# Attention over eight heads on one core: moving two projection items to odd steps, and a VectorE maximum ahead of a reciprocal

**Profiler page.** One profiled execution on the slowest core, in us unless ns is written; L12 is line 12 of the kernel. 1 busy time (PEld: TensorE's weight loads), 2 busy tenths in 40 slices (PEclk: granted clock), 3 DMA queues, 4 the chain that ended last, 5 costly groups with the idle time before them and its releaser, 6 DMA issues. The chain is left out here.

```text
span 3434.5 us, 59026 instructions
## 1 busy us (share of the span) xinstructions
PE 3369.2 (98%) x22656; PEld 3045.6 (89%) x22656; DVE 2064.8 (60%) x3485; ACT 1832.9 (53%) x3537; POOL 1096.3 (32%) x1044
## 2 busy tenths in 40 slices
PE   8999999999999999999999999999999999999999
PEld 5998898898898898899889889889998999989998
DVE  3786687587488488578668758743443434434333
ACT  2786588488488488578658848822222222222221
POOL 2345245245245244434524524512020220202200
PEclk9999999999999999999999999999999999999999
DMA  9333432533532533524343253331121211112101
GB/s 346 92 106 100 130 97 76 158 87 87 160 87 77 151 97 83 156 79 108 101 126 100 76 159 83 93 111 51 61 74 38 74 50 62 57 55 74 50 25 38
DMA packets 203191, 329.08 MB, mean 96 GB/s; under 512 B 23584, under 2 KB 154784, under 8 KB 200864
## 3 DMA queue, kind: packets, MB, share of 16 engines
q1 hardware_dynamic: 202912, 325.30, 31.8%
HBM read 178.41 MB, written 46.14 MB: 65 GB/s over the span
## 5 line engine op out<-in xcount | busy, mean ns | idle before, releaser
L1178 POOL TENSOR_SCALAR probs<-probs,inverse 128x1024 f32<-128x1024 f32 x512 | 575.5, 1125 | 1140.8 <-DVE inverse L1093 1140.8
L1097 DVE TENSOR_TENSOR pt_lo<-turn,pt_hi 128x512 fp32r<-128x512 f32 x1024 | 700.5, 685 | 72.6 <-ACT pt_hi L992 51.9
L984 ACT ACTIVATE probs<-slot,neg_max 128x1024 f32<-128x1024 f32 x512 | 569.6, 1113 | 206.5 <-DVE neg_max L1087 206.5
L992 ACT ACTIVATE pt_hi<-turn 128x512 fp32r<-128x512 f32 x1024 | 610.0, 596 | 127.7 <-PE turn L854 112.3
L854 PE MATMUL turn<-tables,probs 128*128 128x128 f32 x4096 | 619.4, 274 | 35.4 <-POOL probs L1178 19.3
L1087 DVE TENSOR_REDUCE neg_max<-slot 128x1 f32<-128x1024 f32 x512 | 619.1, 1211 | 1.2
L854 PEld LDWEIGHTS turn<-tables,probs 128*128 128x128 f32 x4096 | 485.3, 141 | 122.4 <-POOL probs L1178 28.2
L870 PE MATMUL mix<-pt_hi,vt 128*128 128x256 f32 x2048 | 494.1, 323 | 3.8 <-DVE pt_lo L1097 2.8
L870 PE MATMUL mix<-pt_lo,vt 128*128 128x256 f32 x2048 | 410.4, 281 | 0.0
L1690 POOL TENSOR_SCALAR probs<-probs,inverse 128x1024 f32<-128x1024 f32 x64 | 71.6, 1119 | 922.5 <-DVE inverse L1609 922.5
L870 PEld LDWEIGHTS mix<-pt_hi,vt 128*128 128x128 f32 x2048 | 309.3, 191 | 7.1 <-DVE pt_lo L1097 4.4
(11 more groups left out here) (160 smaller groups left out, 6765.5 us busy)
## 6 DMA issues: line engine op xcount, KB each, us to landing
q_both<-stage SPq DMA_DIRECT2D x496, 128.0 KB, 2.4
x_in<-x SPq DMA_DIRECT2D x88, 512.0 KB, 4.4
w_b<-w_split_dram SPq DMA_DIRECT2D x64, 512.0 KB, 4.2
w_a<-w_split_dram SPq DMA_DIRECT2D x64, 512.0 KB, 4.7
k_both<-stage SPq DMA_DIRECT2D x256, 64.0 KB, 2.0
x_in<-x SPq DMA_DIRECT2D x64, 256.0 KB, 4.0
probs<-x SPq DMA_DIRECT2D x32, 512.0 KB, 5.1
x<-probs SPq DMA_DIRECT2D x32, 512.0 KB, 5.5
```

The costliest lines, as they stand in the source:

```text
L984: nc.scalar.activation(probs[:, k, :], slot[:, r.slot(("S", i, e)), :], ACT.Exp, bias=neg_max[:, k:k + 1], accum_out=total[:, k:k + 1]).th ...
L992: nc.scalar.activation(pt_hi[:, a], turn[:, a % 2], ACT.Copy).then_inc(turn_hi, 1)
L1097: nc.vector.tensor_tensor(pt_lo[:, a], turn[:, a % 2], f(pt_hi[:, a]), ALU.subtract).then_inc(turn_lo, 1)
L1178: nc.gpsimd.tensor_scalar(probs[:, k, :], probs[:, k, :], inverse[:, k:k + 1], 1.0, ALU.mult, ALU.mult).then_inc(probs_ready, 1)
```

**Timings so far.**

| quantity | before |
|---|---|
| median of 3 executions | 3438.24 us (3438.15 to 3438.86) |
| profiled execution | 3436.35 us, its span 3434.5 us |
| TensorE busy | 3369.2 us, 98% of the span |
| VectorE busy | 2064.8 us, 60% |
| ScalarE busy | 1832.9 us, 53% |
| GpSimd busy | 1096.3 us, 32% |
| mean granted clock of TensorE | 0.997 of full speed |
| stretch 100 to 2080 us: TensorE busy | 1947.48 of 1980 us |

**Computes.**

```python
# B, C, H, W = 8, 512, 32, 32; N_HEAD = 8; hd = 64
n = _group_norm(x, gn_w, gn_b)
qkv = jnp.einsum('dc,bchw->bdhw', qkv_w, n).reshape(B, N_HEAD, 3 * hd, H, W)
q, k, v = jnp.split(qkv, 3, axis=2)
attn = jnp.einsum('bnchw,bncyx->bnhwyx', q, k) * scale
attn = jax.nn.softmax(attn.reshape(B, N_HEAD, H, W, H * W), axis=-1)
o = jnp.einsum('bnhwyx,bncyx->bnchw', attn, v).reshape(B, C, H, W)
x = jnp.einsum('dc,bchw->bdhw', out_w, o) + out_b[None, :, None, None] + x
```

**Change tried.** Two things are changed in the first layer. The table BESIDE says which item is projected in step t of a pair: (0, n) is item n of the pair itself, (1, n) one of the next pair. Item Q+2 goes from t=2 to t=1 and LATE from t=4 to t=3; K+1 and K+2 of the next pair go from t=1 and 3 to t=2 and 4. In the last pair, where the items of a next pair fall away, this means that steps 25 and 27 have an item and steps 24, 26 and 28 have none; before, steps 26 and 28 had one and steps 24, 25 and 27 had none. Second, in odd steps VectorE takes the maximum of head 0 of the step's own tile ahead of the reciprocal of head 1 of the tile before; in even steps the order stays.

```diff
-        BESIDE = (1, K), (1, K + 1), (0, Q + 2), (1, K + 2), (0, LATE), (1, K + 3), (1, Q), (1, Q + 1)
+        BESIDE = (1, K), (0, Q + 2), (1, K + 1), (0, LATE), (1, K + 2), (1, K + 3), (1, Q), (1, Q + 1)
...
                 for s in range(LAG, STEPS + LAG):
                     c = s - LAG
                     turn_los(c, 0)
-                    if LAG < s <= STEPS:
+                    if LAG < s <= STEPS and s % 2 == 0:
                         inverses(s - 1, 1)
                     if s < STEPS:
                         maxima(s, 0)
+                    if LAG < s <= STEPS and s % 2 == 1:
+                        inverses(s - 1, 1)
                     turn_los(c, 1)
                     if s < STEPS:
                         inverses(s, 0)
```

**Forecast.** TensorE was taken as the limit in nearly all of the first layer, with waits in each batch's last pair; 1.15 us a batch, 9 us in eight, plus 1 us in the last batch gave 10 us: 3428.5 us, between 3421.5 and 3436.

**Effect.** Change in run time: -0.36%.

The changed kernel takes 3426.23 us (median, 3423.95 to 3428.4) against 3438.57 us of the kernel before in the same series: a ratio of 0.9964 (95% interval 0.9954 to 0.9974), 12.3 us or 0.36% faster. The profiled execution of the changed kernel has a span of 3424.0 us.

A forecast was written before the change was run, and what follows sets the result against it.

The forecast's parts named there:

- steps 26 and 28: Last pair of each batch, without an item after the change: step 26 6.75 instead of 7.0 us, step 28 6.3 instead of 6.99.
- where the time was lost: First layer, last pair of each batch: TensorE waits at steps 25, 26 and 28; nearly everywhere else TensorE is the limit.
- the 1.02 us wait for the scaled tile: TensorE at steps 26 and 28, 1.02 us each for GpSimd's tile: early maximum saves about 0.5, items fill the rest.
- step 24: Last pair of each batch: shorter by 0.2 us, since step 23 hands over sooner.
- the sum of 10 us: Whole gain: 1.15 us a batch, 9 us in eight batches, plus 1 us in the last batch.
- the last batch's steps 29 and 31: Steps of the last batch that have no item either: 1 us gained there.
- The rival half: Even steps stay at step 24's 6.9 us through ScalarE's lag; only some 2 us won, 3436 us; no chance of its own.

**Why the prediction was right, and where its steps were off.**

The prediction said 3428.5 us (3421.5 to 3436) and "faster"; 3426.23 us was measured, 12.3 us less than before. A projection item is 256 columns of the keys or queries, made by TensorE in a step beside its other work. From step 2 on, steps 24, 25 and 27 of a batch had none before the change, and steps 24, 26 and 28 have none after; in the last batch steps 29 to 31 have none either way. The length of a step runs from its first turn to that of the next one.

**The main cause is the early maximum.** With the items left in their old places and only VectorE's order changed, the kernel took 3421.25 us and a batch 1.73 us less than before; with only the items moved it took 3434.36 us and a batch 0.51 us less; with both, 3426.23 us and 1.43 us less. So the maximum adds 0.92 us to what the items win, while the items take 0.30 us from what the maximum wins. Where an odd step has no projection item, a chain is the limit that runs over four engines: maximum on VectorE, exponentials on ScalarE, reciprocal on VectorE, scaling on GpSimd, turn on TensorE. The old order held the maximum behind a reciprocal that waited 0.40 us for the exponentials of the other head, although nothing in this step needed that reciprocal. With the order alone changed the maximum of step 25 started 0.56 us sooner after the step's first turn, and steps 25 and 27 went from 6.95 and 6.92 to 6.40 and 6.37 us. The two edits share this gain. In the changed kernel the moved items fill steps 25 and 27 again (6.96 and 6.97 us), which costs the 1.10 us that the maximum wins there, and steps 26 and 28 give back 0.91 us; with the items alone moved they give 0.82. Of the 0.92 us that the maximum adds beside the items, 0.48 lie in step 32.

**Right: where the time was lost.** The prediction looked only at the last pair of heads in each batch, although the page of the profile before shows TensorE busy for 98% of the span. Steps 2 to 23 changed by 0.1 us a batch. The Trainium skill warns in "Perfetto Trace Analysis", section "Identifying the Most-Contended Engine", that the busy share of matmuls is not a good measure of how close TensorE is to its limit. This trace agrees with the warning; the reason that the Trainium skill gives there, that pipelined matmuls look smaller in a trace, is not tested by any run here. Steps 24 and 25 before lack an item, whose matmuls take TensorE 1.44 us from the first to the turn behind them, and still took 6.91 and 6.95 us. TensorE is shown busy for 5.92 us in each, only 1.08 us less than the 7.00 us of step 26 with an item. The length of a step showed the loss, the busy share over the span did not.

**Right for the changed kernel, but no reason to move the items.** The prediction said that the early maximum takes half of the 1.02 us wait for the scaled tile and the items fill the rest, that steps 25 and 27 stay near 6.94 us, and that the gain then comes from steps 26 and 28. All of this came: the waits for the scaled tile went, steps 25 and 27 took 6.96 and 6.97 us, and steps 26 and 28 gave 0.91 us a batch. What it didn't ask is what the early maximum wins where the items are left. Filling a wait with work wins only what the step that gave up the work gets shorter. Moved out of steps 26 and 28, the items left even steps that still had the late maximum: 6.83 and 6.25 us. Left in place, they leave steps 25 and 27 without an item, with the early maximum: 6.40 and 6.37 us. Over steps 25 to 28 that is 27.01 us with both edits and 26.76 with the maximum alone. So the moved items took back about 0.3 us a batch, although with the maximum alone TensorE still waits 0.70 us for the scaled tile at step 26 and 0.69 at step 28. A wait that had gone from the list was no time won: with the items alone moved that wait was gone too, for 0.51 us a batch.

**Right in size: steps 26 and 28.** Forecast 6.75 and 6.3 us, measured 6.83 and 6.25. The forecast had them held by the maximum behind the reciprocal, then the exponentials and the two halves into which a turned tile is split, the high one by ScalarE and the low one by VectorE. In the kernel before this chain can be read in step 24, which had no item either (VectorE, ScalarE, VectorE, TensorE, each from its own timeline; the last row is the first turn of step 25):

```profile
534.40 0.16 DVE L1093 RECIPROCAL inverse<-total 128x1 f32<-128x1 f32 x1 [0.40 <-ACT probs L984]
534.48 1.20 DVE L1087 TENSOR_REDUCE neg_max<-slot 128x1 f32<-128x1024 f32 x1
...
535.72 1.11 ACT L984 ACTIVATE probs<-slot,neg_max 128x1024 f32<-128x1024 f32 x1 [0.87 <-DVE neg_max L1087]
...
536.83 0.59 ACT L992 ACTIVATE pt_hi<-turn 128x512 fp32r<-128x512 f32 x1
...
537.45 0.69 DVE L1097 TENSOR_TENSOR pt_lo<-turn,pt_hi 128x512 fp32r<-128x512 f32 x1 [0.33 <-ACT pt_hi L992]
...
538.29 0.63 PE L854 MATMUL turn<-tables,probs 128*128 128x128 f32 x4 [0.81 <-DVE pt_lo L1097]
```

That this chain sets the length was shown by taking the maximum first in the even steps too, with the items still moved: steps 26 and 28 fell to 6.27 and 5.86 us and the kernel to 3409.73 us. The forecast also had step 28 shorter than step 26 because ScalarE has no norm work ahead of it. The trace after bears that out, though no run takes the norm work away. ScalarE does 0.81 us of it at the start of step 26 and none at the start of step 28. These rows are that work and the first exponentials of either step, for whose sum the reciprocal waits:

```profile
546.18 0.81 ACT L1009 ACTIVATE n_hi<-x_in,norm_b,norm_a 128x512 fp32r<-128x512 f32 x1
...
547.37 1.12 ACT L984 ACTIVATE probs<-slot,neg_max 128x1024 f32<-128x1024 f32 x1
...
560.59 1.11 ACT L984 ACTIVATE probs<-slot,neg_max 128x1024 f32<-128x1024 f32 x1
```

The exponentials start 1.71 us after the first turn of step 26 and 1.13 us after that of step 28, 0.58 us apart, as the two lengths are.

**Wrong: step 24.** The prediction had it 0.2 us shorter, since step 23 would hand over sooner. It stayed at 6.91 us, bound by its own maximum, which the change leaves behind the reciprocal; with the maximum first there too it took 6.35 us. Nor had step 23 much to hand over sooner. In it VectorE is late by the group norm's coefficients, and its reciprocal had not waited in the kernel before:

```profile
526.16 0.16 DVE L452 TENSOR_TENSOR norm_a<-norm_rstd,vecs 128x4 f32<-128x4 f32 x1 [1.13 <-POOL norm_rstd L444]
...
527.24 0.15 DVE L1093 RECIPROCAL inverse<-total 128x1 f32<-128x1 f32 x1
527.31 1.20 DVE L1087 TENSOR_REDUCE neg_max<-slot 128x1 f32<-128x1024 f32 x1
```

The last row starts right behind the reciprocal; to move a reciprocal that doesn't wait saves at most its own 0.15 us there, and none of it reached TensorE in step 24.

**Left out of the sum: step 32.** It went from 6.16 to 5.68 us, 0.48 us a batch and so 3.4 us over the seven batches in which it shows. Its second turn had waited 0.53 us for the last low half of step 31. The early maximum put into step 31 alone brought this, and 0.55 us in step 31 of the last batch, and took 3433.32 us. So it is in part luck that the sum of 10 us came near the 11.3 us that the traces show: the missing 3.4 us stood against the 1.6 us of step 24 in eight batches, which weren't there. Steps 26 and 28 and the last batch's steps 29 and 31 (1 us forecast, 0.87 measured) were sized well. The sum itself gives 3428.2 us (10 us off 3438.24) where the prediction wrote 3428.5, which changes nothing.

**The rival half came.** The prediction's strongest way to miss was that the even steps stay at 6.9 us because ScalarE carries its lag into them. Steps 24 and 26 did stay near it, at 6.91 and 6.83 us, but they fell by 0.56 us each when VectorE took the maximum first. So ScalarE's lag alone did not hold them. Step 28 went to 6.25 us.

**The order on one queue.** All of this rests on VectorE doing its instructions in the order of the program. The Trainium skill states in "DVE: scalar operands, raw-bit mode, write accounting and state across instructions", section "Flops that outlive an instruction", that the engine's queue is one in-order queue. The traces agree: in step 25 before the change the maximum, whose scores were done at 540.32 us, started only at 541.22, behind a reciprocal that had waited 0.40 us; after the change it stood behind none.

What stays open is the last 1 us: the medians differ by 12.3 us, the steps account for 11.3, and the executions of the changed kernel alone scatter over 4.5 us. With the maximum alone the two differ by more: 17.1 us by the medians, 14.2 by the steps of its profiled execution, which at 3425.57 us was the slowest of four.

**What to carry to other kernels.**

On an in-order engine, put the instruction that starts the longest chain ahead of one that waits and whose result is needed only later; here that alone, in odd steps, was worth 0.47% by the measured ratio (0.41% by the steps), and in odd and even steps, together with the moved items, 0.81%. The early maximum in all steps with the items left in their places was not run; that it would be faster still is not shown. Before moving work into an idle stretch, ask what the stretch that gives it up will be bound by without it: the gain is only what that one gets shorter. Compare lengths of like steps with and without a piece of work; equal lengths are a sign that another chain sets them, even where the busy share says 98%.

**What was not expected.**

The start differs from run to run, with the same work ahead of it: the first turn of the first batch lies at 104.02 us before and at 105.95 us after, and in the four other kernels between 103.29 and 106.11 us. The spans are thus uncertain by some 3 us, a quarter of this change's effect, while the length of a given step repeats within some 0.02 us from batch to batch, the last batch and a few steps aside. For an effect of 0.3% the steps decide more than the median does.
